# Chunk-state products of a Mamba-2 layer on bf16 halves in three passes, in place of float32

### Which function is being tuned?

```python
zxbcdt = hidden_states @ in_proj_w.T          # gate | x, B, C | dt
xBC = silu(conv(xBC) + conv_b)                # depthwise, 4 taps
xs = x * dt[..., None]
Y_diag = einsum('bhcij,bcjhd->bcihd', Gm * L, xs)
decay_states = exp(A_cumsum[..., -1:] - A_cumsum)
states = einsum('bckhn,bhck,bckhd->bchdn', B, decay_states, xs)
Y_off = einsum('bckhn,bchdn,bhck->bckhd', C, carried_states, state_decay)
y = (Y_diag + Y_off + D_res) * silu(gate)     # group norm, then y @ out_proj_w.T
```

### What was edited?

The chunk-state products no longer take `bnat` and `xd` in float32. `bnat` becomes bf16 high and low halves: ScalarE writes the high half as it did the whole, and VectorE subtracts it from the PSUM bank for the low half (`bn_low`, last in the group's last unit); the bank is free after VectorE's part. `xd` still comes from VectorE in float32; ScalarE copies it to bf16 ahead of the decays 2 and 3 of the unit, and GpSimd subtracts for the low half ahead of the gated output's (`state_low`). TensorE then runs 21 bf16 products for the 7 float32 ones.

```diff
-        bnat = sb("bnat", [P, NCH, NS])
+        bnat = sb("bnat", [P, 2, NCH, NS], BF16)
...
+        xdp = sb("xdp", [P, 2, NCH, P], BF16)
...
+        xd_hi, xd_lo = event("xd_hi"), event("xd_lo")
+        bn_hi = sem("bn_hi")
...
-                pe.wait_ge(xd_f.sem, xd_f.at(n))
+                pe.wait_ge(xd_lo.sem, xd_lo.at(n))
                 for c in range(NCH - 1):
-                    m = pe.matmul(pb[:, c * P:(c + 1) * P], bnat[:, c], xd[:, c],
-                                  start=True, stop=True)
+                    m = three(pb[:, c * P:(c + 1) * P], bnat[:, 0, c], bnat[:, 1, c],
+                              xdp[:, 0, c], xdp[:, 1, c], True, True)
...
-                    A(bnat[:, 4 * b:4 * b + 4].rearrange("p c n -> p (c n)"), pa[b][:],
-                      ACT.Copy).then_inc(bank_free[b], 1)
+                    A(bnat[:, 0, 4 * b:4 * b + 4].rearrange("p c n -> p (c n)"), pa[b][:],
+                      ACT.Copy).then_inc(bn_hi, 1)
...
                     bcw_take(g + 1, (2, 4).index(v))
+                act.wait_ge(xd_f.sem, xd_f.at(n))
+                if not (first and v == 0):
+                    act.wait_ge(states.sem, states.at(n - 1))
+                A(xdp[:, 0].rearrange("p c n -> p (c n)"), xdf, ACT.Copy).then_inc(xd_hi.sem, 1)
                 decay(2)
                 decay(3)
...
+            def bn_low(g, count):
+
+                for b in range(2):
+                    dve.wait_ge(bank_full[b], count)
+                    dve.wait_ge(bn_hi, 2 * g + b + 1)
+                    dve.tensor_tensor(bnat[:, 1, 4 * b:4 * b + 4].rearrange("p c n -> p (c n)"), pa[b][:],
+                                      bnat[:, 0, 4 * b:4 * b + 4].rearrange("p c n -> p (c n)"),
+                                      ALU.subtract).then_inc(bank_free[b], 1)
...
-                times(1, xdf, xd_f, states)
+                times(1, xdf, xd_f, xd_lo)
...
                     cb_take(g + 1, count("cb"))
+                    bn_low(g + 1, count("bn"))
...
+            def state_low(m):
+
+                pool.wait_ge(xd_hi.sem, xd_hi.at(m))
+                pool.tensor_tensor(xdp[:, 1].rearrange("p c n -> p (c n)"), xdf,
+                                   xdp[:, 0].rearrange("p c n -> p (c n)"),
+                                   ALU.subtract).then_inc(xd_lo.sem, 1)
...
                     split_bc(g + 1, (2, 4).index(v))
+                state_low(n)
                 if not (first and v == 0):
                     gate_low(n - 1, (v - 1) % UPG)
```

More of the change, by code:

```diff
@@ L1095, in step @@
                     ct_take(0)
+                    bn_low(0, 5)
                     return
```

### What did one profiled run look like?

How to read it: one execution, slowest core, us unless ns; L and a number is a source line. 1 busy time by engine, 2 the same in 40 slices (tenths; PEclk the granted TensorE clock), 3 DMA queues, 4 the chain that set the end, 5 groups by cost and what they waited for, 6 DMA issues and landing times.

```text
span 1756.2 us, 27873 instructions
## 1 busy us (share of the span) xinstructions
PE 1630.4 (93%) x10944; PEld 964.5 (55%) x10944; DVE 1480.3 (84%) x2073; ACT 1121.6 (64%) x1584; POOL 884.7 (50%) x431
## 2 busy tenths in 40 slices
PE   4478899999999999999999999999999999999745
PEld 2245566555665566555665566555665566555422
DVE  5859888888888888888888888888888888899688
ACT  3356676677666776667666776677666776667223
POOL 2114444664456644764456644764456644673353
PEclk8789999999999999999999999999999999999977
DMA  3042122121312222121212222112211221111201
GB/s 110 8 131 68 50 62 66 57 62 32 91 44 68 62 62 61 50 62 42 80 46 67 62 63 60 54 59 58 74 50 52 62 62 54 57 52 48 95 1 48
DMA packets 51466, 104.97 MB, mean 60 GB/s; under 512 B 16264, under 2 KB 19976, under 8 KB 51336
## 3 DMA queue, kind: packets, MB, share of 16 engines
q1 hardware_dynamic: 51336, 103.19, 20.1%
HBM read 97.98 MB, written 4.98 MB: 59 GB/s over the span
## 4 chain that ended last, share of the span: by engine, by line
PE 76%; DVE 14%; issue 4%; ACT 4%; DMA 1%; POOL 0%; SPq 0%; ACTq 0%; DVEq 0%
PE pa L429 19%; PE pa L431 18%; PE pa L430 18%; PE pd L534 6%; PE pb L581 5%; PE pb L611 5%; PE pb L567 2%; PE pc L519 2%; DVE bcT L989 2%; DVE st L1166 2%; DVE xT L989 2%; DVE gl L1118 1%; PE pa L621 1%; DVE hp L1236 1%; DVE acc L959 1%
## 5 line engine op out<-in xcount | busy, mean ns | idle before, releaser
L989 DVE SCALAR_TENSOR_TENSOR xT<-xpad,par,xT 128x1024 f32<-128x1024 f32 x192 | 431.3, 2246 | 6.7 <-ACT xT L767 2.2
L429 PE MATMUL pa<-hs,ws 128*128 128x512 bf16 x1024 | 394.0, 385 | 7.8 <-ACT bcT L744 7.7
L431 PE MATMUL pa<-hs,ws 128*128 128x512 bf16 x1024 | 393.4, 384 | 0.0
L430 PE MATMUL pa<-hs,ws 128*128 128x512 bf16 x1024 | 393.3, 384 | 0.0
L1379 POOL TENSOR_TENSOR yt<-yt,eb 128x896 f32<-128x896 f32 x64 | 133.5, 2086 | 444.7 <-DVE eb L1039 444.7
L1384 POOL TENSOR_TENSOR ys<-yt,ys 128x1024 bf16<-128x1024 f32 x64 | 150.0, 2344 | 208.9 <-ACT ys L790 208.8
L1118 DVE TENSOR_TENSOR gl<-pc,cbm 128x512 f32<-128x512 f32 x256 | 171.8, 683 | 45.2 <-ACT pc L811 45.2
L429 PE MATMUL pa<-wo,ys 128*128 128x512 bf16 x512 | 197.0, 385 | 12.0 <-DVE accg L1051 4.1
L848 ACT ACTIVATE zT<-pa 128x512 f32<-128x512 f32 x128 | 76.1, 598 | 201.1 <-PE pa L431 201.0
L1356 POOL TENSOR_TENSOR ws<-raw,ws 128x1024 bf16<-128x1024 f32 x65 | 143.4, 2206 | 118.4 <-ACT ws L733 118.4
L430 PE MATMUL pa<-wo,ys 128*128 128x512 bf16 x512 | 196.2, 383 | 0.0
(11 more groups left out here) (168 smaller groups left out, 2974.5 us busy)
## 6 DMA issues: line engine op xcount, KB each, us to landing
raw<-in_w_sets SPq DMA_DIRECT2D x65, 512.0 KB, 3.6
eb<-ecs_dram SPq DMA_DIRECT2D x128, 256.0 KB, 4.1
rawo<-in_wo_w SPq DMA_DIRECT2D x64, 256.0 KB, 3.5
bcraw<-in_bc_w SPq DMA_DIRECT2D x16, 256.0 KB, 2.7
accg<-in_hT SPq DMA_DIRECT2D x2, 1024.0 KB, 6.3
csl<-cs_dram SPq DMA_DIRECT2D x128, 6.0 KB
csr<-cs_dram SPq DMA_DIRECT2D x128, 6.0 KB
hs<-in_hidden SPq DMA_DIRECT2D x1, 2048.0 KB, 11.7
```

Source lines behind the costliest of these rows:

```text
L429: pe.matmul(out, lhi, rhi, start=start, stop=False)
L430: pe.matmul(out, lhi, rlo, start=False, stop=False)
L431: return pe.matmul(out, llo, rhi, start=False, stop=stop)
L989: dve.scalar_tensor_tensor(dst, xpad[:, i:i + L], taps[:, i:i + 1], dst, ALU.mult, ALU.add).then_inc(ev_sem, 1)
```

### How fast was the old version?

| what | value |
|---|---|
| time, median of 3 runs | 1757.23 us (1756.82 to 1760.71) |
| profiled execution: its own time, its span | 1757.98 us, 1756.2 us |
| mean granted TensorE clock | 0.965 |
| PE busy | 1630.4 us (93%) |
| VectorE (DVE) busy | 1480.3 us (84%) |
| ScalarE (ACT) busy | 1121.6 us (64%) |
| GpSimd (POOL) busy | 884.7 us (50%) |
| PE busy, 300 to 1464 us, six equal windows | 193.63 of 194.00 us each |
| chain of waits, by engine | PE 76%, DVE 14%, issue 4%, ACT 4% |
| Relu and Exp of `decay` (L809, L811) | 588 and 582 ns each, x256 each |
| low half of the gated output on POOL (L1384) | 2344 ns each, x64 |

### What was expected?

The prediction took TensorE to bound the kernel (busy 193.63 of 194.00 us in six middle windows). It summed 1757 - 31 (products) + 44 (kept tile's bank) + 13 (group ends) = 1783 us, range 1760 to 1812.

### Faster or slower?

The edit cost 8.2% of the run time.

The changed kernel takes 1903.68 us (median of 4, 1896.60 to 1910.41) against 1757.34 us for the kernel before: a ratio of 1.082, 95% interval 1.080 to 1.085, or 146 us more. The prediction was 1783 us, with 1760 to 1812 as its range.

A forecast was written before the change was run, and what follows sets the result against it.

The forecast's parts named there:

- TensorE saves 0.49 us a unit, 31 us, all on the path: Chunk-state products on TensorE: 21 bf16 products take 1.17 us, seven float32 ones 1.66; 31 us saved over 64 units.
- The state products have room for the copy and the subtraction: Between xd and the state products: 8 us, enough for ScalarE's copy (1.05 us) and GpSimd's subtraction (2.3 us).
- TensorE waits for the kept tile's bank: 2.7 us in v = 6, the traced unit, 44 us in all: At the z projection: TensorE waits for ScalarE's kept copy in v = 5, 6, 7 and 0, 44 us in all.
- VectorE's convolution and scan end 1.5 us later, which costs only at a group's end, 13 us: After late masked matrices 2 and 3: `cb_take` and transposed B wait at group ends, 1.8 us seven times, 13 us.
- More GpSimd work may also lengthen VectorE's operations: On VectorE, beside GpSimd's added work: operations may take longer; no size was given.
- The way to the other side: High-half copy comes early as VectorE makes xd earlier; bank waits shrink to some 10 us, time 1740 us; faster 0.09.

### Why was the prediction wrong?

**The main cause.** The change costs 146 us because ScalarE's bf16 copy of xd is put ahead of decays 2 and 3, the last two of the four that it makes in a unit for VectorE's masked matrices, so that these wait for xd too. That stretches a ring of dependences that runs through VectorE, GpSimd and ScalarE from one unit's scan to the next, past what TensorE needs. In the traced unit, the seventh of a group's eight, the ring took 24.75 us without any TensorE work in it. With the 21 bf16 products alone, and no halves made in the loop, the kernel took 1747 us; with ScalarE's copy in its place and still no GpSimd subtraction it took 1899 us, of the change's 1904. So the copy in that place is worth 152 us over the products alone. Most of that is the place: with the copy moved behind the decays and the first kept tile (an output tile that ScalarE copies out of a PSUM bank), again without the subtraction, the kernel took 1777 us.

It acts twice. The decays come late, and VectorE stands before its masked matrices: 94.2 us of idle time against 45.2. In the traced unit decays 2 and 3 had ended before xd began; in the changed kernel they end 4.5 us after its start. And ScalarE's copy and square of the gated output come late, so that GpSimd's subtraction and sum on them start under the convolution: its passes went from 431.3 to 478.0 us. These two, 49 + 47 us, are 96 of the 146; that they add up like this is arithmetic on the rows, not a separate run. The convolution's passes for B and C grew too, from 61.7 to 84.0 us, but VectorE's idle time before them shrank from 24.4 to 1.2 us, so together the two did not grow. VectorE's new subtractions for the low half of B, with the waits before them, take 16 us, and its eight float32 copies of 128x1024 grew from 7.8 to 20.2 us. With the late copy and the subtraction kept, the wait for the decays was gone (33.4 us idle), but the kernel still took 1856 us, as the subtraction behind the copy pushed more GpSimd work under the convolution.

TensorE's clock is a rival for a part of it. Its mean over the 48 middle units was 0.96 of 2.4 GHz, against 1.00 before, with TensorE busy for 87% of the span and not 93%; by the shortest unit at each place of a group I estimate 25 us for it, which no run shows alone. This loss goes with the copy's place, as the clock is 0.99 with the late copy and no subtraction.

**TensorE saves 0.49 us a unit, 31 us, all on the path.** The spacing of 0.056 us held exactly. The size was off: the diagonal products start 0.1 us later than the sum of spacings says, so the saving is 0.39 us, 25 us in all, and only 11 us of it showed when the products ran alone (1747 against 1758). That it was all on the path was wrong: in that run the last and first unit of a group became 0.5 us longer together instead of 0.8 shorter; which wait took over there was not shown.

**The state products have room for the copy and the subtraction.** This was right: TensorE waited 1.8 us for the low half of xd in the whole kernel. It was the wrong place to look for a price.

**TensorE waits for the kept tile's bank: 2.7 us in v = 6, the traced unit, 44 us in all.** The mechanism was there, 2.63 us in the traced unit and 30.4 us over the kernel; v = 5, priced at 1.5 us a group, waited 1.1 us once. As a term of the sum it failed. In the traced unit the wait cost nothing: TensorE's chunk states were done while VectorE was still in the convolution, and the chain of waits from its scan to the next holds no TensorE work. Of a group's growth of 18.4 us, 7.2 lie in the units without a kept tile. With the late copy no such wait was left and the kernel was still 98 us slower than before. Copying the first kept tile ahead of all this settled nothing: the kernel took 1922 us, but TensorE then waited for the second tile's bank, 40.5 us in all. How much of the 30.4 us is in the time is open; it can't be the 146.

**VectorE's convolution and scan end 1.5 us later, which costs only at a group's end, 13 us.** This is the step that failed. The wait for the decays was right (1.09 + 0.41 us in the traced unit), but the convolution's stretch of 1.5 us was left out, so the scan starts 12.7 us behind the start of xd and not 9.5. And I let the delay end in slack in seven units out of eight: of the 18.4 us that a group grew by, 11.9 lie in v = 1 to 6, away from its end. Behind the scan VectorE has the sum on the diagonal products and the decayed sum, then come GpSimd's addition, the gating and the next xd, so a delay before the convolution comes back a unit later; in the traced chain it is VectorE's own order that hands it on. I followed one unit from TensorE's point of view and never added up the ring itself, though its parts were all in the trace.

**"More GpSimd work may also lengthen VectorE's operations"** stood without a price, at nothing in the sum, and it named the wrong work for this order. The subtraction alone costs 21 us over the products alone, but with the early copy it costs 5 us, within the runs' spread. What matters is which GpSimd operations start while VectorE runs an operation with both tensor inputs in SBUF. The times of one pass of the convolution (min/median/max in ns), before and in the change:

```profile
L989 DVE SCALAR_TENSOR_TENSOR xT<-xpad,par,xT x192: 1275/2177/3354, 66.6 to 1616.9; 128x1024 f32<-128x1024 f32 x192
```

```profile
L996 DVE SCALAR_TENSOR_TENSOR xT<-xpad,par,xT x192: 1274/3031/3280, 65.5 to 1753.7; 128x1024 f32<-128x1024 f32 x192
```

A pass takes 1.28 us when GpSimd is idle, and up to 3.35 us behind one of its operations; in between it depends on how much of that operation is left. Of the 192 passes 51 took over 3 us before and 105 in the change.

**The way to the other side**, 1740 us because the copy would come early enough, did not happen; it is near what the products alone take.

What stays open: how much of the 152 us is the late decays and how much the stretched convolution (no run has one without the other at the early place; by VectorE's rows of the two kernels it is 60 us more idle time before the masked matrices and 45 us more in the convolution's passes), what the clock takes of it, and why only 11 of 25 us of TensorE's saving show.

### What carries over to other kernels?

Before pricing side work on an engine that has idle time, add up the ring of dependences that crosses from one iteration to the next through the other engines, and compare it with the bound engine's work: here 0.39 us of TensorE a unit was bought with a ScalarE copy of 1.06 us and two decays behind it, on a ring that then took 24.75 us where TensorE had needed 22.3, and the pace changed owner. A stall that is plainly visible on the old bottleneck may be worth nothing once it isn't one; look in the trace of the run that should remove it whether it is gone or has only moved. Where a copy must wait for something new, look at what stands behind it in the same queue, and at what that in turn releases on the next engine.

### What did the runs show of the hardware?

A VectorE operation with both tensor inputs in SBUF and a GpSimd operation don't run side by side here: they take turns, a whole instruction at a time. In the changed kernel's unit the first pass ends at 1118.30, GpSimd's operation runs until 1120.28, the second pass ends 1.1 us after that, GpSimd's next one ends at 1123.57, and the third pass ends 1.1 us later; a pass alone is 1.28 us, and the GpSimd operation that waited shows 3.34 us (2.34 where it waits for nothing). The same holds for the gating product, 1.22 us alone and 3.13 us beside GpSimd's weight split (1108.74 to 1110.87), and for a float32 copy of 128x1024 from SBUF to SBUF, 0.68 us alone and 2.46 us beside GpSimd. Operations with one input in PSUM are not touched: `xd` and `xs` take 1.21 us and the masked matrices 0.69 us with GpSimd busy or idle. The Trainium skill, in "SBUF — State Buffer", section "SBUF: two separate sides", says that the port pair shared by the two engines is an exclusive lock, which whichever operation starts first holds for its whole instruction. The traces here agree, with 1.28 and 3.03 us for the same pass.
